# Layer 0 of a graph network: own rows transposed in the first norm's stage and held on chip

### Which function is being tuned?

```python
def layer0(x, edge_idx, W0, b0, W1, b1, W2, b2):
    row, col = edge_idx[0], edge_idx[1]
    h = jnp.concatenate([x[row], x[col]], axis=-1)
    h = softplus(h @ W0 + b0)
    h = softplus(h @ W1 + b1)
    return segment_sum(h @ W2 + b2, row, num_segments=x.shape[0])

def layer1(h, W1, b1, W2, b2, gamma, beta, src, dst):
    z = h + segment_sum(h[src], dst, num_segments=n)
    z = relu(z @ W1 + b1) @ W2 + b2
    z = (z - z.mean(0)) * rsqrt(z.var(0) + eps) * gamma + beta
    return h + relu(z)

h = relu(layernorm(x))
x = x + layer0(h, stack([src, dst]), ...)
h = relu(layernorm(x))
x = x + layer1(h, ..., src, dst)
```

### Which lines change?

`prepare` loads x with node `s*128+p` on partition p (before: `p*8+s`), so that a row's piece in DRAM is 256 bytes instead of 2 KB, and stores `h0_table` in the same layout. PE turns each block's normed rows there (four transposes of 128x128), and ACT copies the 128x512 result to `h0_cols`, an SBUF tensor of 100 KB in each partition that lasts to the end of `edges0`. In `edges0` the own units have no `turn_rows` and no `take_in`: their `layer1` reads `h0_cols`. `own_rows` is still loaded, for the far units. The first gather of a block waits for an `exp` of the block before instead of a transpose. To make room, `src_s` and `dst_s` are loaded at the start of `survey` instead of in `setup`, `x1` is written in place of `total`, and `squared` has one buffer instead of two.

```diff
@@ survey
+                        sp.dma_start(src_s[:, :], src.rearrange("(p j) -> p j", p=P_)).then_inc(s_edges, 16)
+                        sp.dma_start(dst_s[:, :], dst.rearrange("(p j) -> p j", p=P_)).then_inc(s_edges, 16)
...
+                        dve.wait_ge(s_edges, 16 * 2)
                         V.tensor_copy(src_f[:, :], src_s[:, :])
@@ prepare
-                                sp.dma_start(xin[q][:, :], x[bass.ds(b * NB, NB), :]
-                                             .rearrange("(p s) f -> p (s f)", p=P)).then_inc(x_loaded[q], 16)
+                                sp.dma_start(groups(xin[q][:, :], D), x[bass.ds(b * NB, NB), :]
+                                             .rearrange("(s p) f -> p s f", p=P)).then_inc(x_loaded[q], 16)
...
+                        def turn_cols(b, q, turn):
+                            pe.wait_ge(normed_done, b + 1)
+                            wait_from(pe, cols_kept, b - 1)
+                            for j in range(HALF):
+                                last = nc.tensor.transpose(banks[4 + q % 2][:, j * P:(j + 1) * P],
+                                                           normed[q][:, 2 * j * D:2 * (j + 1) * D], ident[:, :])
+                            last.then_inc(cols_turned, 1)
+                        rounds(pe, [(0, pack), (3, turn_cols)], BLOCKS)
...
-                            act.dma_start(h0_t[bass.ds(b * NB, NB), :].rearrange("(p s) f -> p (s f)", p=P),
-                                          normed[q][:, :]).then_inc(stored[q], 16)
+                            act.dma_start(h0_t[bass.ds(b * NB, NB), :].rearrange("(s p) f -> p s f", p=P),
+                                          groups(normed[q][:, :], D)).then_inc(stored[q], 16)
+
+                        def keep_cols(b, q, turn):
+                            act.wait_ge(cols_turned, b + 1)
+                            A(h0_cols[:, bass.ds(b * TW, TW)], banks[4 + q % 2][:, :], ACT.Copy).then_inc(cols_kept, 1)
...
-                        rounds(act, [(2, log_variance), (0, square), (1, move), (2, invert), (2, normalise), (3, store)], BLOCKS)
+                        rounds(act, [(2, log_variance), (0, square), (1, move), (2, invert), (2, normalise), (3, store), (4, keep_cols)],
+                               BLOCKS)
@@ edges0
-                                        wait_from(pool, turned, NU * (b - 1) + (2, 4, 5)[k], passed_pool)
+                                    if j == 0 and k == 0:
+                                        wait_from(pool, exp1_done, NU * (b - 1) + 1, passed_pool)
+                                    elif j == 0:
+                                        wait_from(pool, turned, GK * (b - 1) + k + 1, passed_pool)
...
-                                if kind == "own":
-                                    for j in range(HALF // 2):
-                                        at = (k * HALF + 2 * j) * D
-                                        last = T(ps_in[:, j * P:(j + 1) * P], own_rows[q][:, at:at + 2 * D], ident[:, :])
...
-                                pe.wait_ge(in_ready, NU * b + i + 1)
+                                if is_far(i):
+                                    pe.wait_ge(in_ready, GK * b + k + 1)
                                 wait_from(pe, exp1_done, NU * b + i)
...
                                         last = M(ps_1[:, h * w:(h + 1) * w], w0_own[:, h * HID:(h + 1) * HID],
-                                                 in_t[at][:, 0:w], start=True, stop=True)
+                                                 h0_cols[:, bass.ds(b * TW + k * w, w)], start=True, stop=True)
...
-                            out = [(0, layer1(i)), (1, layer2(unit(1))), (-1, turn_rows(unit(-1))), (2, layer3(unit(2)))]
+                            out = [(0, layer1(i)), (1, layer2(unit(1)))]
+                            if is_far(unit(-1)):
+                                out.append((-1, turn_rows(unit(-1))))
+                            out.append((2, layer3(unit(2))))
```

More of the change, by code:

```diff
@@ L151, in gnn_program @@
         iota_row = sb("iota_row", [128, NB])
-        src_s = sb("src_s", [SURVEY_P, COLS], I32)
-        dst_s = sb("dst_s", [SURVEY_P, COLS], I32)
         block_start = sb("block_start", [128, BLOCKS], I32)
@@ L220, in _ @@
                 V.tensor_scalar(half_mean[D:128, :], pair_mean[D:128, :], w_high, None, ALU.mult)
-                dve.wait_ge(s_w, 16 * 20)
+                dve.wait_ge(s_w, 16 * 18)
                 dve.wait_ge(s_own, 1)
@@ L269, in _ @@
                 col = lambda v: v.rearrange("(p a) -> p a", a=1)
-                loads = [(src_s[:, :], src.rearrange("(p j) -> p j", p=SURVEY_P)),
-                         (dst_s[:, :], dst.rearrange("(p j) -> p j", p=SURVEY_P)),
-                         (w0_s[:, :], w0), (w1_s[:, :], w1), (w2_s[:, :], w2),
+                loads = [(w0_s[:, :], w0), (w1_s[:, :], w1), (w2_s[:, :], w2),
                          (b0_s[:, :], col(b0)), (b1_s[:, :], col(b1)),
@@ L278, in _ @@
                     loads += [(w0_parts[k][h:h + D, :], w0[k * D:(k + 1) * D, :]) for k in range(2)]
-                assert len(loads) == 20
+                assert len(loads) == 18
                 for to, fr in loads:
@@ L300, in survey @@
                 s = phase_semaphores(ph, "survey")
-                next_s, as_int = whole("next_s", I32), whole("as_int", I32)
+                src_s, dst_s, next_s, as_int = (whole(n, I32) for n in ("src_s", "dst_s", "next_s", "as_int"))
                 (src_f, dst_f, next_f, own, own_upto, own_before, edge, rank, blk_of, next_blk, seam, tile_of, sub_of,
@@ L318, in survey @@
                                                             small("fault_sum", 1, 128), small("total_off", 1, 128))
+                s_edges = s("edges_loaded")
                 s_next, s_end, s_const, s_later, s_chain, s_pe, s_out = (
@@ L466, in _, with prepare @@
                         sp.wait_ge(s_out, 32)
-        def prepare():
+        def prepare(h0_cols):
             K = 3
@@ L496, in prepare @@
                      "normed_done", "unpacked"))
+                cols_turned, cols_kept = s("cols_turned"), s("cols_kept")
                 from_sub_ready, local_turned, local_moved, local_stored = (
@@ L514, in load_x @@
                             if is_last(b):
-                                p = TAIL // SUBS
-                                sp.dma_start(xin[q][0:p, :], x[b * NB:N, :].rearrange("(p s) f -> p (s f)", p=p))\
+                                full, left = TAIL // P, TAIL % P
+                                sp.dma_start(groups(xin[q][:, :], D)[:, 0:full, :], x[b * NB:b * NB + full * P, :]
+                                             .rearrange("(s p) f -> p s f", p=P)).then_inc(x_loaded[q], 16)
+                                sp.dma_start(xin[q][0:left, full * D:(full + 1) * D], x[b * NB + full * P:N, :])\
                                   .then_inc(x_loaded[q], 16)
                             else:
-                                sp.dma_start(xin[q][:, :], x[bass.ds(b * NB, NB), :]
-                                             .rearrange("(p s) f -> p (s f)", p=P)).then_inc(x_loaded[q], 16)
+                                sp.dma_start(groups(xin[q][:, :], D), x[bass.ds(b * NB, NB), :]
+                                             .rearrange("(s p) f -> p s f", p=P)).then_inc(x_loaded[q], 16)
                         rounds(sp, [(0, load_x), (0, load_raw)], BLOCKS)
@@ L573, in sum_columns @@
                         def sum_columns(b, q, turn):
-                            dve.wait_ge(x_loaded[q], 16 * (turn + 1))
+                            dve.wait_ge(x_loaded[q], 16 * (turn + 1) + (16 if is_last(b) else 0))
                             V.tensor_reduce(mean[q][:, :], groups(xin[q][:, :], D), AX.X, ALU.add).then_inc(sum_done, 1)
@@ L619, in pack @@
                             last.then_inc(pack_done, 1)
-                        rounds(pe, [(0, pack)], BLOCKS)
+                        def turn_cols(b, q, turn):
[6 more added lines that the diff above has]
+                        rounds(pe, [(0, pack), (3, turn_cols)], BLOCKS)
                         pe.wait_ge(from_sub_ready, 1)
@@ L647, in normalise @@
                             wait_from(act, stored[q], 16 * turn)
+                            wait_from(act, cols_turned, b - RING + 1)
                             act.wait_ge(rstd_done, b + 1)
@@ L660, in store @@
                             hold(act, normed_done, b + 1, passed_act)
-                            act.dma_start(h0_t[bass.ds(b * NB, NB), :].rearrange("(p s) f -> p (s f)", p=P),
-                                          normed[q][:, :]).then_inc(stored[q], 16)
+                            act.dma_start(h0_t[bass.ds(b * NB, NB), :].rearrange("(s p) f -> p s f", p=P),
[3 more added lines that the diff above has]
+                            A(h0_cols[:, bass.ds(b * TW, TW)], banks[4 + q % 2][:, :], ACT.Copy).then_inc(cols_kept, 1)
```

(82 more changed lines are left out.)

1 line of the change is left out of this document (removed).

### Where does the old version spend its time?

How to read it: one execution, slowest core, us unless ns; L and a number is a source line. 1 busy time by engine, 2 the same in 40 slices (tenths; PEclk the granted TensorE clock), 3 DMA queues, 4 the chain that set the end, 5 groups by cost and what they waited for, 6 DMA issues and landing times. The chain is left out here.

```text
span 2144.5 us, 37416 instructions
## 1 busy us (share of the span) xinstructions
PE 1499.0 (70%) x10067; PEld 1102.8 (51%) x10067; DVE 1074.0 (50%) x3261; ACT 976.5 (46%) x2310; POOL 1084.1 (51%) x1151
## 2 busy tenths in 40 slices
PE   0011129999999999999999999547656566666655
PEld 0011117777777777777777777423444334444434
DVE  5899963444444444544444445414533333333344
ACT  0366656666666666666666666301211111111144
POOL 0699964343434343344343434266666666666700
PEclk9999999999999999999999999768977777777765
DMA  1344432433333343343434343322322222222259
GB/s 30 88 122 123 125 109 60 107 90 97 94 93 99 88 103 84 80 106 88 99 85 102 88 98 94 68 40 53 65 51 51 51 52 51 52 51 51 35 170 312
DMA packets 341017, 187.87 MB, mean 88 GB/s; under 512 B 281564, under 2 KB 307561, under 8 KB 340967
## 3 DMA queue, kind: packets, MB, share of 16 engines
q1 hardware_dynamic: 292388, 129.09, 23.1%
q0 software_dynamic: 28224, 32.57, 9.0%
q10 hardware_dynamic: 20354, 25.65, 3.3%
HBM read 131.42 MB, written 55.79 MB: 87 GB/s over the span
## 5 line engine op out<-in xcount | busy, mean ns | idle before, releaser
L784 POOL DMA_INDIRECT fast_gathered<-h_table,fast_gather_i x441 | 421.3, 955 | 625.9 <-PE bank L928 409.5
L1118 POOL DMA_INDIRECT fast_gathered<-h_neighbours_table,fast_index_i x441 | 425.4, 965 | 198.8 <-issue 187.4
L1020 ACT ACTIVATE fast_h<-bank,b_s 128x384 f32<-128x384 f32 (+1 forms) x490 | 301.0, 622 | 329.6 <-PE bank L939 196.1
L1179 PE MATMUL node_sums<-twice,fast_self_rows 128*64 128x128 f32 x784 | 136.2, 401 | 249.2 <-DMA fast_gathered<-h_neighbours_table,fast_index_i 231.3
L1027 ACT ACTIVATE fast_h<-fast_h 128x384 f32<-128x384 f32 (+1 forms) x490 | 273.8, 559 | 0.0
L1210 ACT ACTIVATE fast_z_in<-node_sums 128x512 f32<-128x512 f32 x49 | 29.3, 597 | 532.4 <-PE node_sums L1185 359.3
L816 DVE TENSOR_TENSOR fast_message<-bank,b_s 128x192 f32<-128x192 f32 x147 | 52.6, 358 | 437.4 <-PE bank L974 347.8
L1179 PEld LDWEIGHTS node_sums<-twice,fast_self_rows 128*64 128x64 f32 x784 | 114.4, 209 | 292.1 <-issue 249.6
L1185 PE MATMUL node_sums<-fast_hot,fast_gathered 128*64 128x256 f32 (+1 forms) x980 | 221.2, 442 | 24.5 <-issue 24.2
L953 PE MATMUL bank<-fast_h,w_s 128*128 128x384 f32 (+1 forms) x490 | 222.4, 536 | 0.5 <-ACT fast_h L1027 0.5
L1164 DVE BATCH_NORM_STATS2 z_stats<-z_t (+1 forms) x48 | 33.3, 694 | 361.2 <-issue 182.1
(11 more groups left out here) (231 smaller groups left out, 2677.4 us busy)
## 6 DMA issues: line engine op xcount, KB each, us to landing
fast_local<-local_rows SPq DMA_DIRECT2D x49, 576.0 KB
h_neighbours_table<-fast_h_rows SPq DMA_DIRECT2D x49, 320.0 KB
fast_self_rows<-h_neighbours_table SPq DMA_DIRECT2D x49, 320.0 KB
h_table<-prep_normed ACTq DMA_DIRECT2D x49, 256.0 KB, 2.3
fast_own_rows<-h_table SPq DMA_DIRECT2D x49, 256.0 KB
x_plus_h<-fast_x SPq DMA_DIRECT2D x49, 256.0 KB
finish_resid<-x_plus_h SPq DMA_DIRECT2D x49, 256.0 KB
prep_xin<-in_x SPq DMA_DIRECT2D x48, 256.0 KB
```

The lines of the kernel that those rows point to most:

```text
L784: pool.indirect_dma_start(gathered[slot][:, j * D:(j + 1) * D], None, h0_t, bass.IndirectOffsetOnAxis(ap=gather_i[q][:, n:n + 1], axis=0))\
L1020: A(to[at][:, 0:w], psum[:, 0:w], ACT.Exp, bias=b_s[:, :]).then_inc(done, 1)
L1118: pool.indirect_dma_start(gathered[q][:, c * MW:(c + 1) * MW], None, h1_t, bass.IndirectOffsetOnAxis(ap=index_i[q][:, c:c + 1], axis=0))\
L1179: nc.tensor.matmul(banks[6 + q % 2][h * D:(h + 1) * D, k * P:(k + 1) * P], self_rows[q][:, at:at + D], twice[:, :], start=(k == 0), stop=F ...
```

### How fast was the old version?

| what | value |
|---|---|
| median of 3 runs | 2134.45 us (2132.37 to 2137.1) |
| the profiled execution's own time | 2146.18 us |
| its span | 2144.5 us |
| mean granted clock of TensorE | 0.899 |

### What happened to the run time?

Change in run time: -3.5%.

The changed kernel takes 2060.91 us (median of 4 runs, 2058.15 to 2061.49) where the kernel before takes 2135.32 us (median of 4): 0.9652 of it, with a 95% interval of 0.9635 to 0.9668, or 74.4 us less. Its profiled execution took 2061.28 us, with a span of 2059.1 us and a mean granted clock of 0.894. The profiled execution of the kernel before was 11 us above that median; three of its blocks in layer 0 were stretched by 5.9, 1.6 and 2.8 us.

The account below looks back on a forecast made before the run. The prediction took TensorE to bound layer 0; its gain of 49 x 1.5 = 73 us, less 2 us at the norm's stage's end and 3 us in the survey, gave 68 us net and 2066 us, between 2036 and 2096.

Parts of the forecast that it names:

- TensorE bounds layer 0: In layer 0's stage TensorE is the limit, busy 569 of 600 us, while ScalarE is busy 380.
- The wait ahead of the own units' first matmul comes back: In layer 0, TensorE's 47.1 us idle before own units' first matmul, 1.04 us a block, was expected back nearly whole.
- The transposes take 0.45 us of the path: In layer 0, removing four transposes a block, booked at 0.77 us, shortens TensorE's path by only about 0.45 us.
- ScalarE loses two copies: In layer 0 ScalarE drops two copies a block, a reason to expect nearly all of TensorE's idle 1.04 us a block back.
- The norm's stage takes in the transposes and the copy: There four transposes and a copy of about 0.69 us a block fit: ScalarE has 1.36 us free, TensorE is nearly idle.
- 2 us at that stage's end: At the end of the norm's stage, the added transposes and copy were charged 2 us.
- 3 us in the survey: At the survey's start, VectorE waits for the edge lists that now load there: 3 us, an estimate.
- The way to lose: In the norm's stage, eight times the packets could make DMA the limit: 6.2 us a block, 91 us, about 2157 us.
- The net forecast of 68 us: Whole kernel: 73 us gained in layer 0, less 2 us and 3 us of costs; chance of over 0.2% faster 0.93.

### Why was the prediction right, and where its terms were not?

The change gained 74.4 us (2135.32 to 2060.91 us) because TensorE, which bounds layer 0, no longer waits for ScalarE to come round to the copy of the own columns. That wait alone, put back with a copy of a single column in the old place, no transposes, and the matmuls still reading the held columns, took the kernel to 0.9988 of the time before, where the changed kernel has 0.9652: 72 us. A copy of full width in that place made it 80 us, and the transposes on top 87 us, which is all that layer 0 gained. What the change costs outside layer 0 takes some 10 to 12 us off.

- **TensorE bounds layer 0: right.** It was busy 569 of 600 us, and 498.49 of 500 after; ScalarE 380 of 600 and 337 of 500.
- **The wait ahead of the own units' first matmul comes back, 1.04 us a block or 51 us: right in kind, too small.** It is worth 72 us with a copy of one column, and 80 us with the copy at its full width, which this term took in. The forecast took the idle time that the profile books, and that is counted from the modelled end of the matmul before, which lies behind the start that the next one could have. Start times give it better. In one block the first own matmul followed the matmuls before it by 1.30 us (714.62 to 715.92) and follows by 0.61 after the change, 0.69 us less, where 0.52 us of idle were booked; the second followed by 1.71 and follows by 1.13, 0.58 less, where 0.42 were booked. Together 1.27 us a block by these two, and 1.44 us with the wait put back alone (20.82 against 19.38 us a block).
- **The transposes take 0.45 us of the path, 22 us: the time that TensorE gives to them was right, the term was not.** Put back alone, they lengthen each of two steps by 0.22 us and cost 26 us. But on top of the awaited copies they add only 0.12 us to a block (21.22 against 21.10) and about 7 us to the time: while TensorE has to wait for the copy anyway, the transposes lie in the wait. So the two terms may not be added as the forecast did. Its 51 + 22 = 73 us fell short of the 87 us that layer 0 gained: the wait was 29 us too small (51 for 80), and the transposes on top of it 15 us too large (22 for 7).
- **That ScalarE loses two copies helps only by ending the wait.** Two copies of 128x256 put back into ScalarE's order, from a fixed address and with nobody waiting, left the time at 0.9643 of the kernel before (0.9605 to 0.9682), where the changed kernel has 0.9652.
- **The norm's stage takes in the transposes and the copy: right.** ScalarE's copy of 128x512 takes 0.57 us, and its wait for GpSimd fell from 1.30 to 0.79 us a block. VectorE was busy in all of 100 us before and after, and GpSimd's steps of a block stayed 4.41 us apart, as these rows show, kernel before and kernel after:

```profile
280.30 3.18 POOL L551 TENSOR_TENSOR prep_centred<-prep_xin,prep_mean 128x512 f32<-128x512 f32 x1 [0.30 <-DVE prep_mean L579]
283.59 0.63 ACT L634 ACTIVATE prep_squared<-prep_centred 128x512 f32<-128x512 f32 x1 [1.30 <-POOL prep_centred L551]
284.71 3.18 POOL L551 TENSOR_TENSOR prep_centred<-prep_xin,prep_mean 128x512 f32<-128x512 f32 x1 [0.30 <-DVE prep_mean L579]
```

```profile
285.56 3.18 POOL L553 TENSOR_TENSOR prep_centred<-prep_xin,prep_mean 128x512 f32<-128x512 f32 x1 [0.30 <-DVE prep_mean L581]
287.30 0.57 ACT L677 ACTIVATE h_cols<-node_sums 128x512 f32 x1
288.85 0.63 ACT L644 ACTIVATE prep_squared<-prep_centred 128x512 f32<-128x512 f32 x1 [0.79 <-POOL prep_centred L553]
289.97 3.18 POOL L553 TENSOR_TENSOR prep_centred<-prep_xin,prep_mean 128x512 f32<-128x512 f32 x1 [0.30 <-DVE prep_mean L581]
```

- **2 us at that stage's end and 3 us in the survey: both too small, 9.7 us in all.** In the survey VectorE gets the last of its lists at 30.48 us instead of 25.23, 5.2 us later; three lists now load there instead of one, which is the likely reason. At the end of the norm's stage the transposes of `local_rows` stand behind the last of the new ones in TensorE's order. They start 11.7 us later, and the stage ends 9.7 us later, 4.4 us more than the survey's delay alone would make it. The rows of these two places, kernel before and kernel after:

```profile
25.23 0.58 DVE L350 CAST survey_next_f<-survey_next_s 125x800 f32<-125x800 int32 x1 [4.32 <-DMA survey_next_s<-survey_end_of_all]
295.59 1.12 PE L623 MATMUL node_sums<-ident,prep_from_sub 128*128 128x128 f32 x4 [1.80 <-DVE prep_from_sub L592]
```

```profile
30.48 0.58 DVE L347 CAST survey_next_f<-survey_next_s 125x800 f32<-125x800 int32 x1 [3.81 <-DMA survey_next_s<-survey_end_of_all]
307.32 1.06 PE L633 MATMUL node_sums<-ident,prep_from_sub 128*128 128x128 f32 x4
```

- **The way to lose, DMA as the limit of the norm's stage through 256-byte pieces, didn't come.** The packets did come (20354 before and 64258 after for the same 25.65 MB on the queue of the table's stores). The DMA share of the stage went from 0.43 to 0.53, and the stage's step stayed 4.41 us; nothing shows the 6.2 us a block that the forecast set for this case. The Trainium skill, "DMA: Bandwidth & Descriptors", section "Specifications", puts line rate at 512 bytes and more, and says that the engine reads, modifies and writes below that. Here the smaller pieces did cost engine time, 0.10 of the share; but the bytes read from HBM are 131.42 MB on both pages, so no extra reads show.

The order of the work explains why so short a copy held TensorE so long. ScalarE took its operations in the order written in every stretch read here: two exps, a ln, the copy. In the kernel before:

```profile
713.96 1.23 ACT L1020 ACTIVATE fast_h<-bank,b_s 128x384 f32<-128x384 f32 x2 [0.36 <-PE bank L939]
715.09 0.51 ACT L1027 ACTIVATE fast_h<-fast_h 128x384 f32<-128x384 f32 x1
715.50 0.37 ACT L1012 ACTIVATE fast_in_t<-bank 128x256 f32<-128x256 f32 x1
```

The copy of 0.37 us came to its turn at 715.50 us, though the rows had been turned since 714.8, and TensorE's matmul on it started at 715.92. The Trainium skill, "PSUM — Partial Sum Buffer", section "Engine vs sequencer instructions", calls ScalarE's queue strict FIFO; the traces agree.

The net forecast of 68 us stands against 74.4. Its gain was some 14 us too small (73 for 87) and its costs 5 to 7 us too small (5 for 10 to 12); the two pull the net in opposite directions, so part of the closeness is luck.

### What carries over to other kernels?

When two engines alternate, look for the operand that passes through the other engine's order only to be moved; if it can be made in an earlier stage where both have slack, the gain can be the place in the queue that it no longer waits for, as it mostly was here, and not the work of the move. Read such a wait from the starts of operations before and behind it, since idle time booked from modelled ends can understate it (0.52 us here where the starts gave 0.69), and don't add work that lies inside a wait to the wait. Try a wait apart from its work by awaiting a one-column operation in the same place.

### What did the runs show of the hardware?

A copy on ScalarE that reads SBUF at an address taken from a register, with nobody waiting for it, cost 27 us over layer 0, while a copy of the same size from a fixed address, always the columns of the first block, cost nothing that shows (0.9779 and 0.9643 of the time before). Whether the register or the columns read make the difference isn't shown. In 33 places between 360 and 1240 us ScalarE stood for some 2 us, not at the copy but at an exp three operations on, for a releaser that the profile calls remote. With the same copy awaited by TensorE, no such places were listed among ScalarE's longest waits. What ScalarE waits for there stays open.

The kernels before and those with the wait put back show single blocks of layer 0 stretched by 1 to 6 us. The changed kernel has four such blocks, each about 1.2 us longer. In all these traces they lie at some or all of the same four places, 11 blocks apart, and begin at the step from the last far unit to an own unit. Their cause is open.
